# A recommendation tower on one core: sums in longer pieces, one store of the outputs, and no identity products

## The chip, the cores and the metric

The kernel runs on one core of one Trainium2 chip. The metric is the device time of one execution in microseconds. TensorE does the matrix products, VectorE, ScalarE and GpSimd the elementwise work, SyncE (SP) issues most transfers, and GpSimd issues the table gathers.

## The reference, cut to what matters

For each of 512 rows, 16 embeddings of 256 numbers are looked up, then three layers of a compressed interaction network and a small tower give one number.

```python
e = stack([tbl_f[ids[:, f]] for f in range(16)], axis=1)      # (512, 16, 256)
xk = e
for i in range(3):
    z = einsum('bfe,bge->bfge', e, xk).reshape(512, 256, 256) # channels (f, g)
    z = relu(einsum('bce,oc->boe', z, Ws[i]) + bs[i][None, :, None])
    z = sum(z, axis=-1)                                       # (512, 16)
    outs.append(z); xk = broadcast z over e
h = concatenate([outs, dense_ctx], axis=1)                    # (512, 64)
h = relu(h @ W_top1 + b_top1); h = relu(h @ W_top2 + b_top2)
y = h @ W_top3                                                # (512, 1)
```

## The kernel before, in words

The 512 rows are cut into 16 tiles of 32 rows (`NU`), and these into four quarters of four tiles (`PC`, `NK`), `LAST` being the fourth quarter. A tile goes through the engines in stages, and every engine works on several tiles at once; the program of each engine is written out by hand and ordered by semaphores.

- GpSimd gathers the tile's embeddings with four indirect DMAs (L362), two tiles ahead. The gathers of tile n wait until TensorE has transposed tile n-2, since they share a buffer. From tile 2 on GpSimd also makes a part of the pairwise products (`multiply`, L344), and this waits until TensorE has contracted tile n-2 (`y_ready`), since the product buffer `PR` has two places.
- TensorE transposes the tile into PSUM (`transpose`, L707). ScalarE copies it to `XT` (`fill`, L409), VectorE and GpSimd multiply the pairs (L344), ScalarE makes the squares (L415).
- TensorE contracts the products with the first layer's weights (`contract`, L735, ended by L741, whose last product raises `y_ready`). It also makes `U`, the products of the embeddings with the weights of layers 2 and 3 (`layer_u`, L720).
- ScalarE sums relu of the first layer into `zz` (L436). VectorE spreads these sums over a mask (`spread_z`, L593), TensorE spreads them over the partitions (L757), VectorE multiplies with `U` (`outer`, L609), and ScalarE, in the last tiles VectorE and GpSimd too, sums the result (L448, L621, L388 to L398, L630). Sums of the first and second layer go to two halves of a row of `zz`, those of the third to `z2`.
- SP carries the sums of a quarter to the tower's input `H`: from `zz` or `z2` to DRAM (L311), a wait, and back with the partitions turned (L314). It does so for layers 1 to 3 of the first two quarters, layers 1 and 2 of the third and layer 1 of the fourth. The rest reaches `H` through TensorE (`select`, L767) and ScalarE (`read_selected`, L471).
- The tower: L774 (first hidden layer) and its relu (L461, for the last quarter L548 on ScalarE and L692 on VectorE), L781 (second) and its relu (L466), L788 (output) and a copy to `y_sb` (L476). For the first two quarters this is spread over the steps of the loop. For the last quarter the second layer is made with the rows on the partitions (L877 for the bias, L889), and VectorE multiplies it with the last weights and adds up (L695) into `y_last`, one number on each of 128 partitions.
- The end of SP's program stores the first three quarters from `y_sb` (L327), then `y_last`, 128 pieces of 4 bytes (L329), and waits for both.

A step n of TensorE's program (`step`) is in this order: the first half of the contraction of tile n-1, the spreading of tile n-2, the transpose of tile n+1, the second half of the contraction of tile n-1, `layer_u` of tile n. Steps 3 to 6 and 7 to 14 are loops. Ahead of them stand the parts that the change touches:

```python
pe.wait_ge(ident_in, 16)
keep_busy(ZB[:, 2 * P:3 * P], 10)
...
transpose(0, 0, 0)
keep_busy(ZB[:, 2 * P:3 * P], 8)
...
transpose(2, 0, 1)
layer_u(1, 1)
pe.wait_ge(z0_ready, 2)
keep_busy(Y[:, 1, 0:P], 7)
```

`keep_busy` (L792 to L795) multiplies the identity with itself; nothing reads the result.

Of the kernel before, what the change touches and what calls it, by code (L numbers as in the profile page):

```python
# [9 lines left out]
ACT = mybir.ActivationFunctionType  # L10
# [4 lines left out]
P = 128  # L15
# [55 lines left out]
FLOW = 2  # L71
# [13 lines left out]
def build(nc, table, ids, vocab, ident, mask_g, spread, sel, w0, w1l, w2l, b0row, bias,  # L85
          w1, w2, b2, w3, b2row, w3row, dense, out):
    ctx = ExitStack()
    with ctx:
        def sb(name, shape, dt=F32):
            return ctx.enter_context(nc.sbuf_tensor(name, shape, dt))  # L90
# [15 lines left out]
        U = sb("U", [P, (NS + 2) * 2 * SB * F])  # L106
        zz = sb("zz", [P, NS + 1, 2 * SB])
        z2 = sb("z2", [P, NU, SB])
# [79 lines left out]
        h1_ready = sem("h1_ready")  # L188
        h1_dve = sem("h1_dve")
        last_done = sem("last_done")  # L190
        h2_ready = sem("h2_ready")
# [46 lines left out]
        def sum_to(half):  # L238
            s, l = half
            return zz[:, s + 1, SB:2 * SB] if l == 0 else z2[:, s - 1, :]  # L240

        def sums_of(k):

            n0, n1 = PC * k, PC * (k + 1)
            return zz[:, n0:n1, 0:SB], zz[:, n0 + 1:n1 + 1, SB:2 * SB], z2[:, n0:n1, :]

# [27 lines left out]
        def output_psum(k):  # L274
            return YD[0:1, 3 * P:4 * P] if k < FLOW else T_bank[0][1][0:1, 2 * P:3 * P]

# [16 lines left out]
        def _(sp):  # L293
# [32 lines left out]
            sp.wait_ge(y_done, LAST)  # L326
            sp.dma_start(out[:, 0:PW * LAST], y_sb[:, 0:PW * LAST]).then_inc(stored, 16)  # L327
            sp.wait_ge(last_done, 1)
            sp.dma_start(out[:, PW * LAST:B].rearrange("x (n y) -> (x n) y", y=1), y_last[:]).then_inc(stored, 16)  # L329
            sp.wait_ge(stored, 32)  # L330

# [70 lines left out]
        def _(act):  # L402
# [28 lines left out]
            def sum_y(n, h):  # L431
                act.wait_ge(y_ready, 2 * n + h + 1)
                for b in range(CB):
                    y = Y[:, h, b * COLS:(b + 1) * COLS]
                    k = CB * h + b
                    last = act.activation(y, y, ACT.Relu, bias=bias2[:], scale=2.0,  # L436
                                          accum_out=zz[:, n, k:k + 1])
                last.then_inc(z0_ready, 1)
# [95 lines left out]
            sum_y(NU - 1, 1)  # L534
            read_u(NU - 1, (1,))
            relu_prod((NU - 2, 1))
            read_selected(LAST - 1, 2)
            sum_prod((NU - 1, 0))
# [5 lines left out]
            read_selected(LAST, 2)  # L544
            read_hidden2(LAST - 1, 0)
            for c in range(2):
                act.wait_ge(hidden1, 2 * LAST + 1)
                act.activation(h1_of(LAST, c), hidden1_psum(LAST, 0)[:, c, :], ACT.Relu).then_inc(h1_ready, 1)  # L548
            read_hidden2(LAST - 1, 1)
            read_output(LAST - 1)  # L550

        @block.vector
        def _(dve):
# [19 lines left out]
            dve.memset(H[0:ROWS, :], 0.0).then_inc(zeroed, 1)  # L573
            link(dve.memset(zz[:, 0, SB:2 * SB], 0.0))
            dve.wait_ge(bias_in, 16)
# [7 lines left out]
            def spread_z(s, part=None):  # L583
                b0, b1 = piece_blocks(s, part)
                if s < NU and b0 < SB:
                    dve.wait_ge(z0_ready, 2 * s + (1 if b1 == CB else 2))
                if s >= 1 and b1 > SB:
                    wait_sums(dve, (s - 1, 0))
                wait(dve, zb_ready, s if part is None and s < NU else
                     max(piece(*p) for p, (c0, c1) in zip([(NU - 3, None)] + PIECES, [(0, 2 * SB)] + PIECE_BLOCKS)  # L590
                         if c0 < b1 and b0 < c1 and piece(*p) < piece(s, part)))
                nb = b1 - b0
                dve.tensor_tensor(  # L593
                    zx[:, b0:b1, :],
                    zz[:, s, b0:b1].rearrange("q (b x) -> q b x", x=1).broadcast_to([P, nb, F]),
                    (mask_g_sb[:] if (s, part) == (NU - 1, 0) else mask_g_ps).rearrange("q (x g) -> q x g", x=1).broadcast_to([P, nb, F]),
                    ALU.mult).then_inc(zx_ready, 1)

# [89 lines left out]
            sum_prod((NU, 1))  # L688
            dve.wait_ge(weights_in, 16 * 7)
            dve.wait_ge(hidden1, 2 * LAST + 2)  # L690
            for c in range(2):
# [7 lines left out]
        def _(pe):  # L699
# [91 lines left out]

            def keep_busy(to, count):  # L792

                for _ in range(count):
                    pe.matmul(to, ident_sb[:], ident_sb[:], start=True, stop=True)  # L795

            pe.wait_ge(ident_in, 16)
            keep_busy(ZB[:, 2 * P:3 * P], 10)

# [33 lines left out]
            transpose(0, 0, 0)  # L833
            keep_busy(ZB[:, 2 * P:3 * P], 8)
            pe.wait_ge(consts_in, 16 * 5)
# [7 lines left out]
            layer_u(1, 1)  # L843
            pe.wait_ge(z0_ready, 2)
            keep_busy(Y[:, 1, 0:P], 7)
            for n in range(2, LOOP[0]):
# [35 lines left out]
            for half in range(2):  # L882
                first_hidden(LAST, half)
            for q in range(HC1):
                if q < 2:
# [4 lines left out]
            tile.then_inc(hidden2, 1)  # L890
            pe.wait_ge(h2_ready, 2 * LAST)
            outputs(LAST - 1)

# [61 lines left out]
```

## Time and profile before

| | us |
|---|---|
| median of three runs | 196.75 (196.48 to 197.52) |
| the profiled execution | 196.66 |
| its span, first to last instruction | 194.8 |
| TensorE, busy (products) | 152.9 (79%) |
| VectorE, busy | 148.5 (76%) |
| GpSimd, busy | 127.3 (65%) |
| ScalarE, busy | 122.2 (63%) |
| TensorE's granted clock, mean share of full speed | 0.944 |

PE is TensorE's products, PEld its weight loads, DVE VectorE, ACT ScalarE, POOL GpSimd, SPq the queue of SP. A product of 32-bit numbers stands in the trace as two records. Busy time doesn't say what bounds a kernel whose engines wait for each other; a row of the timeline says when an instruction starts and how long it takes, and in brackets how long its engine stood idle before it and what ended that. "remote" there is an event that the profile assigns to no engine of the core, "issue" is time in which the engine waited for nothing that the profile shows.

### The profile page before, as it was taken

The page shows a single profiled execution, that of the slowest core. Times are in us where ns is not written, and L with a number is a line of the kernel's source. Part 1 is how long each engine was busy: PE and PEld are TensorE (multiplying, and loading weights), DVE is VectorE, ACT ScalarE, POOL GpSimd, SP SyncE. Part 2 cuts the span into 40 slices and gives each one's busy share as a digit, 9 for nine tenths or more (in the row PEclk, how much of TensorE's full clock was granted, in tenths as well). Part 3 has the DMA queues.
Part 4 walks back from the last instruction along what each step waited for, and adds up shares of the span by engine and source line. Part 5 has one row for each costly group of instructions (what it writes and reads, how often), then busy time and mean ns, then how long its engine had stood idle before and what let it go on. Part 6 is the DMA issues. An engine that isn't in the chain of part 4 may idle for free.

```text
span 194.8 us, 6389 instructions
## 1 busy us (share of the span) xinstructions
PE 152.9 (79%) x2672; PEld 101.9 (52%) x2672; DVE 148.5 (76%) x141; ACT 122.2 (63%) x429; POOL 127.3 (65%) x88
## 2 busy tenths in 40 slices
PE   2867659969796999696968869778989789996920
PEld 2763248637463446363646546446646566455710
DVE  4097494948888879989897959797979699879300
ACT  2130226245695959595969678686789598988500
POOL 2776421969596959596969777777777738984000
PEclk9996979996999699999999999996999999999995
DMA  2333361030303030303031213121222100000000
GB/s 63 95 114 101 87 198 53 23 108 3 109 3 108 7 109 3 98 11 97 21 91 25 67 45 68 46 63 50 56 53 56 54 3 3 2 3 5 3 0 0
DMA packets 10671, 10.26 MB, mean 53 GB/s; under 512 B 7446, under 2 KB 8344, under 8 KB 10650
## 3 DMA queue, kind: packets, MB, share of 16 engines
q0 software_dynamic: 3072, 8.39, 15.1%
q1 hardware_dynamic: 7434, 1.58, 4.0%
q8 instruction: 14, 0.23, 0.5%
q14 instruction: 7, 0.06, 0.1%
q10 hardware_dynamic: 144, 0.00, 0.0%
HBM read 9.89 MB, written 0.08 MB: 51 GB/s over the span
## 4 chain that ended last, share of the span: by engine, by line
PE 44%; ACT 25%; issue 11%; another core or an unknown queue 7%; POOL 4%; DMA 3%; DVE 1%; SPq 0%; DVEq 0%
PE Y L735 22%; ACT prod L448 11%; ACT Y L436 6%; PE YD L720 6%; POOL X L362 4%; ACT PR L415 3%; PE ZB L757 3%; PE T L707 3%; PE Y L741 3%; ACT XT L409 2%; DMA X<-in_table,idx 1%; PE YD L781 1%; PE T L781 1%; DVE zx L593 1%
## 5 line engine op out<-in xcount | busy, mean ns | idle before, releaser
L344 DVE TENSOR_TENSOR PR<-T,XT 128x1024 f32<-128x1024 f32 (+5 forms) x70 | 103.2, 1508 | 18.3 <-ACT XT L409 9.2
L362 POOL DMA_INDIRECT X<-in_table,idx x64 | 61.7, 963 | 22.9 <-issue 15.4
L735 PE MATMUL Y<-PR,w_sb 128*32 128x272 f32 x1024 | 74.7, 421 | 2.4 <-issue 1.5
L344 POOL TENSOR_TENSOR PR<-XT 128x2048 f32<-128x2048 f32 (+1 forms) x15 | 57.7, 3852 | 26.1 <-remote 10.9
L448 ACT ACTIVATE prod<-prod,bias_sb 128x256 f32<-128x256 f32 x114 | 56.3, 500 | 0.7 <-DVE prod L609 0.7
L735 PEld LDWEIGHTS Y<-PR,w_sb 128*32 128x32 f32 x1024 | 34.0, 116 | 27.3 <-issue 6.6
L436 ACT ACTIVATE Y<-Y,bias 128x136 f32<-128x136 f32 x64 | 21.6, 337 | 32.4 <-remote 21.1
L609 DVE TENSOR_TENSOR prod<-U,ZB 128x2048 f32<-128x2048 f32 (+2 forms) x18 | 33.9, 1893 | 1.8 <-PE ZB L757 1.8
L409 ACT ACTIVATE XT<-T 128x1024 f32<-128x1024 f32 (+1 forms) x18 | 16.5, 924 | 20.3 <-issue 10.9
L720 PE MATMUL YD<-XT,w1l_sb 128*32 128x64 f32 x512 | 15.8, 229 | 11.2 <-issue 11.2
L707 PE MATMUL T<-ident_sb,X 128*128 128x128 f32 x128 | 19.5, 294 | 3.2 <-DMA X<-in_table,idx 3.2
L448 ACT ACTIVATION_READ_ACCUMULATOR prod<-prod,bias_sb 128x1 f32 x114 | 22.0, 193 | 0.0
L707 PEld LDWEIGHTS T<-ident_sb,X 128*128 128x128 f32 x128 | 17.0, 210 | 3.9 <-DMA X<-in_table,idx 3.8
L720 PEld LDWEIGHTS YD<-XT,w1l_sb 128*32 128x32 f32 x512 | 11.0, 112 | 14.6 <-issue 13.7
L415 ACT ACTIVATE PR<-XT 128x1024 f32<-128x1024 f32 x16 | 16.9, 1056 | 0.1
L741 PEld LDWEIGHTS Y<-minus_half,b0row_sb 1*32 1x32 f32 x256 | 5.2, 102 | 17.5 <-issue 17.5
L720 PE MATMUL YD<-XT,w2l_sb 128*32 128x64 f32 x480 | 12.0, 236 | 2.2 <-issue 2.2
L436 ACT ACTIVATION_READ_ACCUMULATOR Y<-Y,bias 128x1 f32 x64 | 12.7, 198 | 0.0
L593 DVE TENSOR_TENSOR zx<-zz,ZB 128x128 f32<-128x128 f32 (+2 forms) x18 | 4.9, 270 | 9.9 <-ACT prod L448 7.7
L720 PEld LDWEIGHTS YD<-XT,w2l_sb 128*32 128x32 f32 x480 | 9.9, 121 | 2.4 <-issue 2.4
L741 PE MATMUL Y<-minus_half,b0row_sb 1*32 1x32 f32 x256 | 9.3, 201 | 1.6 <-issue 1.6
L795 PE MATMUL ZB<-ident_sb 128*128 128x128 f32 x36 | 6.6, 361 | 3.7 <-DMA ident_sb<-in_ident 3.7
(74 smaller groups left out, 92.1 us busy)
## 6 DMA issues: line engine op xcount, KB each, us to landing
X<-in_table,idx POOLq DMA_INDIRECT x64
w_sb<-in_w SPq DMA_DIRECT2D x1, 512.0 KB
w_sb<-in_w SPq DMA_DIRECT2D x1, 226.0 KB
H<-sums_rows SPq DMA_DIRECT2D x9, 8.0 KB, 1.5
sel_sb<-in_sel SPq DMA_DIRECT2D x1, 128.0 KB
w3row_sb<-in_w3row SPq DMA_DIRECT2D x1, 128.0 KB
sums_rows<-zz SPq DMA_DIRECT2D x7, 8.0 KB, 3.8
ident_sb<-in_ident SPq DMA_DIRECT2D x1, 64.0 KB, 2.4
```

What stands on the lines that cost most here:

```text
L344: return eng.tensor_tensor(pr, x0.broadcast_to(shape), x1.broadcast_to(shape), ALU.mult)
L362: pool.indirect_dma_start(out=X[:, n % NV, g, :], out_offset=None, in_=table, in_offset=bass.IndirectOffsetOnAxis(ap=idx[:, NT * n + g:NT ...
L409: act.activation(x, t, ACT.Copy).then_inc(xt_ready, len(qs))
L415: act.activation(pr[:, :, PAIRS:COLS], x.rearrange("q (n f) -> q n f", f=F), ACT.Square, scale=ROOT_HALF).then_inc(squared, 1)
L436: last = act.activation(y, y, ACT.Relu, bias=bias2[:], scale=2.0, accum_out=zz[:, n, k:k + 1])
L448: last = act.activation(q, q, ACT.Relu, bias=bias_sb[:, l + 1:l + 2], accum_out=sum_to(half)[:, b:b + 1])
L593: dve.tensor_tensor(zx[:, b0:b1, :], zz[:, s, b0:b1].rearrange("q (b x) -> q b x", x=1).broadcast_to([P, nb, F]), (mask_g_sb[:] if (s, par ...
L609: dve.tensor_tensor(prod[:, s % NPR, b0:b1, :, :], stage_u(s)[:, b0:b1, :].rearrange("q b (f x) -> q b f x", x=1) .broadcast_to([P, nb, F, ...
L707: last = pe.transpose(T[:, v, h, c, :], X[:, v, 2 * h:2 * h + 2, :].rearrange("q g (e c) -> q c (g e)", c=NC) [:, c, :], ident_sb[:])
L720: last = pe.matmul(u_psum(n, l)[TR * j:TR * j + TR, :], (w1l_sb, w2l_sb)[l][:, c, :], XT[:, v, :, c, CB * F * j:CB * F * (j + 1)], start=c ...
L735: pe.matmul(Y[TR * j:TR * j + TR, h, 0:YC], w0_sb[:, c, :], PR[:, v, h, c, CB * j:CB * (j + 1), :].rearrange("q b s -> q (b s)"), start=c ...
L741: last = pe.matmul(out_d[:, :, PAIRS:COLS], b0row_sb[:], minus_half[:].rearrange("q (b f) -> q b f", b=CB), start=False, stop=True)
```

## The change

1. `zz` is laid out with the layer outermost, so that the sums of four tiles lie together in a partition: a store of them has pieces of 64 bytes instead of four of 16. VectorE's spreading of both layers then reads a pattern of four indices, and one odd piece (`(NU - 1, 1)`) is made by two instructions.
2. The second hidden layer of the third quarter is read by VectorE instead of ScalarE, and its output product goes ahead of L889. ScalarE's copy `read_selected(LAST - 1, 2)` goes ahead of `relu_prod((NU - 2, 1))`.
3. `y_last` is turned into a row by a product with the identity, next to the third quarter's outputs in PSUM; one copy of 256 numbers and one store of 512 follow.
4. The three runs of identity products (10, 8 and 7) are gone.

```diff
-        zz = sb("zz", [P, NS + 1, 2 * SB])
+        zz = sb("zz", [P, 2, NS + 1, SB])
...
-            return zz[:, n0:n1, 0:SB], zz[:, n0 + 1:n1 + 1, SB:2 * SB], z2[:, n0:n1, :]
+            return zz[:, 0, n0:n1, :], zz[:, 1, n0 + 1:n1 + 1, :], z2[:, n0:n1, :]
...
         def output_psum(k):
-            return YD[0:1, 3 * P:4 * P] if k < FLOW else T_bank[0][1][0:1, 2 * P:3 * P]
+
+            return YD[0:1, 3 * P:4 * P] if k < FLOW else T_bank[0][1][0:1, P * k:P * (k + 1)]
...
             sp.wait_ge(y_done, LAST)
-            sp.dma_start(out[:, 0:PW * LAST], y_sb[:, 0:PW * LAST]).then_inc(stored, 16)
-            sp.wait_ge(last_done, 1)
-            sp.dma_start(out[:, PW * LAST:B].rearrange("x (n y) -> (x n) y", y=1), y_last[:]).then_inc(stored, 16)
-            sp.wait_ge(stored, 32)
+            sp.dma_start(out, y_sb[:]).then_inc(stored, 16)
+            sp.wait_ge(stored, 16)
...
             read_u(NU - 1, (1,))
+            read_selected(LAST - 1, 2)
             relu_prod((NU - 2, 1))
-            read_selected(LAST - 1, 2)
             sum_prod((NU - 1, 0))
...
             read_selected(LAST, 1)
             read_selected(LAST, 2)
-            read_hidden2(LAST - 1, 0)
             for c in range(2):
                 act.wait_ge(hidden1, 2 * LAST + 1)
                 act.activation(h1_of(LAST, c), hidden1_psum(LAST, 0)[:, c, :], ACT.Relu).then_inc(h1_ready, 1)
-            read_hidden2(LAST - 1, 1)
-            read_output(LAST - 1)
+            act.wait_ge(output, LAST + 1)
+            act.activation(y_sb[:, PW * (LAST - 1):B], T_bank[0][1][0:1, P * (LAST - 1):P * (LAST + 1)], ACT.Copy)\
+                .then_inc(y_done, 1)
...
-                nb = b1 - b0
-                dve.tensor_tensor(
-                    zx[:, b0:b1, :],
-                    zz[:, s, b0:b1].rearrange("q (b x) -> q b x", x=1).broadcast_to([P, nb, F]),
...
+                mask = mask_g_sb[:] if (s, part) == (NU - 1, 0) else mask_g_ps
+                if (b0, b1) == (0, 2 * SB):
+                    shape = [P, 2, SB, F]
+                    last = dve.tensor_tensor(
+                        zx.rearrange("q (l b) g -> q l b g", l=2),
+                        zz[:, :, s, :].rearrange("q l (b x) -> q l b x", x=1).broadcast_to(shape),
+                        mask.rearrange("q (x y g) -> q x y g", x=1, y=1).broadcast_to(shape), ALU.mult)
+                else:
+                    for l in range(2):
+                        c0, c1 = max(b0, SB * l), min(b1, SB * (l + 1))
+                        if c0 < c1:
+                            last = dve.tensor_tensor(
...
             dve.wait_ge(weights_in, 16 * 7)
+            dve.wait_ge(hidden2, 2 * LAST)
+            for c in range(HC2):
+                dve.tensor_scalar(h2[:, c, :], hidden2_psum(LAST - 1, c), b2_sb[:, c:c + 1], 0.0, ALU.add,
+                                  ALU.max).then_inc(h2_dve, 1)
             dve.wait_ge(hidden1, 2 * LAST + 2)
...
-            keep_busy(ZB[:, 2 * P:3 * P], 10)
...
-            keep_busy(ZB[:, 2 * P:3 * P], 8)
...
-            pe.wait_ge(z0_ready, 2)
-            keep_busy(Y[:, 1, 0:P], 7)
...
             for half in range(2):
                 first_hidden(LAST, half)
+            pe.wait_ge(h2_dve, HC2)
+            outputs(LAST - 1)
             for q in range(HC1):
...
             tile.then_inc(hidden2, 1)
-            pe.wait_ge(h2_ready, 2 * LAST)
-            outputs(LAST - 1)
+            pe.wait_ge(last_done, 1)
+            pe.matmul(output_psum(LAST), y_last[:], ident_sb[:], start=True, stop=True).then_inc(output, 1)
```

## Rows read from the trace of the kernel before

**Rows 1.** Waits of SP's queue: us in total, times, longest us.
```profile
SPq L88 <- DMA out<-y_last: 6.9, 1, 6.9
```

**Rows 2.** Timeline, end: start us, us, engine line operation [idle before <-releaser].
```profile
182.89 0.68 PE L774 MATMUL Y<-H,w_sb 113*128 113x128 f32 x4 [0.45 <-ACT H L471]
...
183.94 1.99 PE L889 MATMUL T<-w_sb,h 128*128 128x256 f32 x8
184.13 0.49 DVE L692 TENSOR_SCALAR h<-YD 128x128 f32<-128x128 f32 x2 [2.56 <-PE YD L774]
...
185.86 0.60 PE L788 MATMUL T<-h,w_sb 128*1 128x128 f32 x4
185.97 0.42 DVE L695 SCALAR_TENSOR_TENSOR weighted<-T,w3row_sb 128x256 f32<-128x256 f32 x1 [1.35 <-PE T L889]
...
186.50 0.27 ACT L476 ACTIVATE y_sb<-T 1x128 f32<-1x128 f32 x1 [2.19 <-PE T L788]
...
187.08 0.36 SPq L329 DMA_DIRECT2D out<-y_last  x1
```

**Rows 3.** DMA issues: count, KB each, median us from issue to landing.
```profile
H<-sums_rows SPq DMA_DIRECT2D x9, 8.0 KB, 1.5
...
sums_rows<-zz SPq DMA_DIRECT2D x7, 8.0 KB, 3.8
```

**Rows 4.** Timeline, two instructions of the size of added ones.
```profile
178.31 0.38 ACT L461 ACTIVATE h<-T 128x256 f32<-128x256 f32 x1
...
178.32 0.43 PE L757 MATMUL T<-zx,spread_sb 128*128 128x64 f32 x2 [1.18 <-DVE zx L593]
```

**Rows 5.** Timeline, head.
```profile
3.65 4.64 PE L795 MATMUL ZB<-ident_sb 128*128 128x128 f32 x20 [3.65 <-DMA ident_sb<-in_ident]
...
10.56 0.75 PE L707 MATMUL T<-ident_sb,X 128*128 128x128 f32 x4 [1.42 <-DMA X<-in_table,idx]
...
11.15 1.95 PE L795 MATMUL ZB<-ident_sb 128*128 128x128 f32 x16
11.35 0.60 ACT L409 ACTIVATE XT<-T 128x512 f32<-128x512 f32 x1 [1.57 <-PE T L707]
...
15.62 0.85 PE L707 MATMUL T<-ident_sb,X 128*128 128x128 f32 x4 [1.79 <-DMA X<-in_table,idx]
...
21.01 1.08 ACT L409 ACTIVATE XT<-T 128x512 f32<-128x512 f32 x2 [7.89 <-remote]
...
21.30 0.95 POOL L362 DMA_INDIRECT X<-in_table,idx  x1 [2.50 <-remote]
...
22.12 8.35 DVE L344 TENSOR_TENSOR PR<-T,XT 128x4096 f32<-128x4096 f32 x4 [3.64 <-ACT XT L409]
...
33.14 1.83 PE L795 MATMUL Y<-ident_sb 128*128 128x128 f32 x14
...
33.44 3.71 POOL L344 TENSOR_TENSOR PR<-XT 128x2048 f32<-128x2048 f32 x1 [7.42 <-ACT XT L409]
```

**Rows 6.** Timeline, the border of steps 2 and 3.
```profile
40.40 0.26 PE L741 MATMUL Y<-minus_half,b0row_sb 1*32 1x32 f32 x8
...
43.06 0.50 PE L720 MATMUL YD<-XT,w1l_sb 128*32 128x64 f32 x19 [1.13 <-issue]
43.25 2.29 DVE L344 TENSOR_TENSOR PR<-T,XT 128x2048 f32<-128x2048 f32 x1 [2.56 <-remote]
...
43.30 3.71 POOL L344 TENSOR_TENSOR PR<-XT 128x2048 f32<-128x2048 f32 x1 [1.23 <-remote]
```

**Rows 7.** Windows: stretch, its us, busy us of five engines, granted clock, DMA share, GB/s.
```profile
16.20:19.50 3.30, 3.14 (x25) 1.20 (x24) 2.29 (x3) 0.00 (x0) 1.99 (x3) 0.50 0.30 88
...
64.20:67.20 3.00, 3.00 (x28) 1.36 (x32) 2.42 (x3) 3.00 (x15) 2.86 (x2) 0.50 0.09 3
```

**Rows 8.** Timeline of TensorE, one half contraction in each of two steps.
```profile
64.14 3.59 PE L735 MATMUL Y<-PR,w_sb 128*32 128x272 f32 x32 [0.36 <-ACT Y L436]
...
73.97 2.04 PE L735 MATMUL Y<-PR,w_sb 128*32 128x272 f32 x32
```

More of the change, by code:

```diff
@@ L189, in build @@
         h1_dve = sem("h1_dve")
+        h2_dve = sem("h2_dve")
         last_done = sem("last_done")
@@ L239, in sum_to @@
             s, l = half
-            return zz[:, s + 1, SB:2 * SB] if l == 0 else z2[:, s - 1, :]
+            return zz[:, 1, s + 1, :] if l == 0 else z2[:, s - 1, :]
         def sums_of(k):
             n0, n1 = PC * k, PC * (k + 1)
-            return zz[:, n0:n1, 0:SB], zz[:, n0 + 1:n1 + 1, SB:2 * SB], z2[:, n0:n1, :]
+            return zz[:, 0, n0:n1, :], zz[:, 1, n0 + 1:n1 + 1, :], z2[:, n0:n1, :]
         def stage_u(s):
@@ L436, in sum_y @@
                     last = act.activation(y, y, ACT.Relu, bias=bias2[:], scale=2.0,
-                                          accum_out=zz[:, n, k:k + 1])
+                                          accum_out=zz[:, 0, n, k:k + 1])
                 last.then_inc(z0_ready, 1)
@@ L573, in _ @@
             dve.memset(H[0:ROWS, :], 0.0).then_inc(zeroed, 1)
-            link(dve.memset(zz[:, 0, SB:2 * SB], 0.0))
+            link(dve.memset(zz[:, 1, 0, :], 0.0))
             dve.wait_ge(bias_in, 16)
@@ L591, in spread_z @@
                          if c0 < b1 and b0 < c1 and piece(*p) < piece(s, part)))
-                nb = b1 - b0
-                dve.tensor_tensor(
-                    zx[:, b0:b1, :],
-                    zz[:, s, b0:b1].rearrange("q (b x) -> q b x", x=1).broadcast_to([P, nb, F]),
-                    (mask_g_sb[:] if (s, part) == (NU - 1, 0) else mask_g_ps).rearrange("q (x g) -> q x g", x=1).broadcast_to([P, nb, F]),
-                    ALU.mult).then_inc(zx_ready, 1)
+                mask = mask_g_sb[:] if (s, part) == (NU - 1, 0) else mask_g_ps
[10 more added lines that the diff above has]
+                            last = dve.tensor_tensor(
+                                zx[:, c0:c1, :],
+                                zz[:, l, s, c0 - SB * l:c1 - SB * l].rearrange("q (b x) -> q b x", x=1)
+                                .broadcast_to([P, c1 - c0, F]),
+                                mask.rearrange("q (x g) -> q x g", x=1).broadcast_to([P, c1 - c0, F]),
+                                ALU.mult)
+                last.then_inc(zx_ready, 1)
             def outer(s, ls, part=None):
@@ L790, in outputs @@
                 last.then_inc(output, 1)
-            def keep_busy(to, count):
-                for _ in range(count):
-                    pe.matmul(to, ident_sb[:], ident_sb[:], start=True, stop=True)
             pe.wait_ge(ident_in, 16)
-            keep_busy(ZB[:, 2 * P:3 * P], 10)
             def step(n, v, r, k=None, part=None):
```

## The prediction

> **What bounds the kernel now.** I read the waits of SP's queue first, since the last thing on a page is what the time ends on. The kernel's last wait is for the store of `y_last`, 6.9 us [rows 1]. Its issue ends at 187.44 (187.08 + 0.36 [rows 2]), so the wait ends near 194.4, some 0.4 before the end of the span (194.8): 128 pieces of 4 bytes keep every engine waiting for 7 us after the arithmetic is over. Second, the timeline of the end [rows 2]: the last hidden layer (L889) at 183.94, the output product of the third quarter (L788) behind it, VectorE's weighted sum (185.97), ScalarE's copy (186.50). The chain here is TensorE, then VectorE for `y_last`; the product L788 runs beside that.
>
> Third, the timeline of the head [rows 5]. The reader is to compare when TensorE's product ends with when its reader starts. The second transpose of tile 0 ends at 11.31 and ScalarE starts at 11.35. After that TensorE has 16 records of identity products (11.15 to 13.1). The transposes of tile 1 end at 16.47, but ScalarE, which waits for them, starts only at 21.01 after 7.89 us idle, GpSimd's next gathers at 21.30 after 2.50 idle, VectorE at 22.12 after 3.64. So TensorE's signal comes some 4.5 us late. The same is seen in every steady step [rows 6]: the contraction ends at 40.66, its readers start at 43.25 and 43.30, and TensorE itself stands still for 1.13 us with nothing to wait for. All of this lies while GpSimd issues gathers (its idle time began at 18.80 in the head, 42.07 in the step). I read it thus: while gathers are issued, TensorE's finished records leave slowly, so each record put ahead of a signal delays the signal. That is a reading, not a row, and the forecast's second term rests on it.
>
> What sets the step is then GpSimd: products 3.7 us, four gathers, and 1.23 us for TensorE's late signal [rows 6], again and again at a distance of some 9.9 us (33.44 to 43.30 [rows 5, 6]). Whatever moves GpSimd forward in the head moves all steps.
>
> **The change part by part.** The profiled execution took 196.66 us, 0.09 under the median of the three runs; I make the sum against it.
>
> Store. `y_last` is turned by one product with the identity, copied with the third quarter's outputs (256 columns), and one row of 2 KB leaves. Before that, the third quarter's output product moves ahead of L889. On the path: L788's four records now come first, 0.60 [rows 2] (I take the whole row, though part of it overlaps); the weighted sum then ends at 186.39 + 0.60 = 186.99. The turning product is two records, 0.43 by the two-record row [rows 4]; the copy of 256 columns 0.38 by the row of that width [rows 4]; three hand-overs some 0.1. The store is issued at 187.9. The landing of one row written to memory has no row. The nearest are 1.5 us (8 KB in 64-byte pieces, the other way) and 3.8 us (512 pieces of 16 bytes, the same way) [rows 3]; I take 1.5, since one piece is nearer to few pieces. End: 187.9 + 1.5 + 0.4 = 189.8 against 194.8, **-5.0**; with 3.8 it is -2.7.
>
> Hidden layer 2 of the third quarter goes from ScalarE to VectorE: two instructions of 0.25 (0.49 for two like them, L692), before which VectorE sat idle 2.56 us [rows 2]. Covered; without that idle time they would cost 0.5. Queued behind its new wait are L692 and the weighted sum, for which TensorE waits; the wait's product ended before that idle stretch. ScalarE loses two copies and gains none. Its copy L471 moving ahead of the ReLU L457 keeps the same work before the same next instruction; at worst ScalarE waits for the selection by one such copy, 0.27 [rows 2].
>
> 64-byte pieces. Seven of nine stores of sums get four times fewer pieces. They land after 3.8 us now [rows 3]. But the hidden layer of the last quarter is let go by ScalarE's copy L471 (182.89 [rows 2]), not by the hop; and the hops of the first two quarters end with the third store, whose pieces are 64 bytes already. I take 0; up to 2.3 (3.8 - 1.5) per hop, in the last one, if ScalarE were not there. SP waits less between its two DMAs, nothing else is queued there. VectorE's spreading L593 reads a four-index pattern, and once splits in two: 0 to 0.4 (a short VectorE instruction is 0.42 [rows 2]); 0 is taken, as VectorE waits 2.56 per step for TensorE [rows 6].
>
> Identity products. Eighteen in the first two runs (20 and 16 records), seven in the third (14) [rows 5]. The first run ends where the first transposes start, and a transpose is also bound by its gather, so taking it away gives 0. The second delays tile 1's signal: without it, the readers start near 16.9 (16.47 and a slower transpose), and GpSimd's fourth set of gathers follows the third at once instead of after 2.50 us idle: 2.50 less the usual pause of 0.3 is **-2.2** for the tile-2 work behind it (VectorE's products start at 18.5 instead of 22.12, so they are not in the way; then the pause of TensorE at the end of that set ends 2.2 earlier). The third run, 1.83 us, stands directly ahead of the contraction that GpSimd needs in the next step: there GpSimd waits 1.23 for it [rows 6], and can gain no more than that, **-1.1** with a hand-over kept. What is late next is GpSimd itself: its products and gathers. Bounds: 0, if the signal is late whatever TensorE did, to -4.6 (2.5 + 1.83 + the 0.3), if GpSimd's row also falls.
>
> Clock. The tile-1 transposes now run at 1.2 GHz: 0.85 [rows 5] becomes at most twice that. It lies under the third gather set (to 18.80) and costs nothing. The first contraction ran at 0.50 of the clock already, with the products in place [rows 7].
>
> Sum: 196.66 - 5.0 - 2.2 - 1.1 = 188.36, so **188.4**.
>
> **Rivals.**
> *Head half.* The lateness in the head comes from the gathers alone, not from TensorE's records ahead. For it: the steps show it too, with no identity products [rows 6]. Against: 11.31 to 11.35 with gathers running [rows 5]. Then only the third run counts: 196.66 - 5.0 - 1.1 = 190.6.
>
> *Head nothing.* The step finds its old phase again, since GpSimd waits for the signal at the end of its gathers whatever came before: 196.66 - 5.0 = 191.7.
>
> *Slow store.* One row waits as long as 128 pieces. Against: the wait is the only one of this length in SP's list. At 6.9: 188.4 + 5.4 = 193.8; at 3.8: 190.7.
>
> *Slower: the clock.* TensorE, with no work early, stays at 1.2 GHz through the first steps. A contraction takes 3.59 us in a stretch granted 0.50 and 2.04 at full clock [rows 7, 8], so a step with two loses 3.1. Place: steps 2 to 4. Price: 3 x 3.1 = 9.3; from 191.7 that is 201.0. It decides from two such steps on (6.2 outweighs 5.0), that is, if the granted clock isn't back at 1.00 by about 47 us. Against: the clock stood at 0.50 from 16.2 on [rows 7] though identity products had run until 13.1, so the head has already paid what they are meant to save. The Trainium skill ("TensorE: Matmul & The Clock Gate", section "Why this matters for your kernels") advises to warm the engine up with matmuls and to leave no idle gaps between bursts, which speaks against this change; by that rule this rival is the outcome, while the row of the first contraction shows the products not to have done it.
>
> *Not as said.* The words say no identity products in the tail; the tail has none before, and the change adds one (`y_last`). It is counted.
>
> **How the numbers follow.** Forecast 0.52, its own range 186.4 to 190; head half 0.20; head nothing 0.12; slow store 0.09; slower by the clock 0.04; more than the forecast (below 186.4) 0.03. The range 186.4 to 191.8 takes in the first three. About 0.5% (1 us) is what a measurement of this kernel can tell from no change. All cases but the clock lie below 195.7: faster 0.94; same 0.02 for a clock loss of just one and a half steps; slower 0.04.
>
> **What would show it.** Right: SP's last wait 1 to 2 us instead of 6.9; ScalarE's fill of tile 1 in two instructions before 18, GpSimd's gathers without a break to about 24; GpSimd's product of step 2 near 31, of step 3 near 40; in the last 10 us, the last output product about 0.6 later behind the start of L889. Wrong: the fill still at 21 (head half); the step-3 product back at 42 or 43 (head nothing); a last wait over 3; a granted clock of 0.50 over two whole steps before 50.

## The result, and the profile after

The changed kernel took 195.78 us, median of ten executions (192.79 to 201.45); the kernel before, beside it on the same chips, 198.38 (196.43 to 199.75). The ratio is 0.9815 with a 95% interval of 0.9741 to 0.9889: 1.9% faster. The forecast, 188.4 against 196.75, is a ratio of 0.958. Two later comparisons of the unaltered changed kernel, in the experiments below, give 0.9804 and 0.9814. A ratio leaves out executions over 1.5% above the fastest of their kernel, among them all six executions in comparisons whose traces show the fall of the clock described below, so a ratio says little of what that fall costs; medians are over all executions.

The profiled execution took 197.72, with a span of 195.92 against 194.77. I read the end first. The waits of SP's queue and the DMA issues of the changed kernel, the rows that answer to [rows 1, 3]:

```profile
SPq L329 <- ACT y_sb L549: 15.1, 1, 15.1
SPq L316 <- DMA sums_rows<-zz: 7.5, 5, 2.2
...
SPq L88 <- DMA out<-y_sb: 0.9, 1, 0.9
```

```profile
H<-sums_rows SPq DMA_DIRECT2D x9, 8.0 KB, 2.1
...
sums_rows<-zz SPq DMA_DIRECT2D x7, 8.0 KB, 1.4
...
out<-y_sb SPq DMA_DIRECT2D x1, 2.0 KB
```

The wait for the last store fell from 6.9 to 0.9. From its issue to the end of the span there are 1.55 us (195.92 - 194.37) where there were 7.69 (194.77 - 187.08): 6.14 are gone. The 64-byte pieces land in 1.4 instead of 3.8. So the rest of the span grew by 7.29, and the timeline of the changed kernel's end, which answers to [rows 2, 4], shows most of it:

```profile
163.44 7.41 POOL L344 TENSOR_TENSOR PR<-XT 128x2048 f32<-128x2048 f32 x2 [3.65 <-PE Y L757]
...
177.26 0.64 PE L790 MATMUL YD<-H,w_sb 113*128 113x128 f32 x4
...
177.74 0.61 PE L790 MATMUL T<-H,w_sb 113*128 113x128 f32 x4
...
180.50 0.43 PE L773 MATMUL T<-zx,spread_sb 128*128 128x64 f32 x2 [2.15 <-DVE zx L603]
...
180.92 2.86 PE L797 MATMUL T<-h,w_sb 128*128 128x128 f32 x16
...
187.01 1.19 PE L790 MATMUL Y<-H,w_sb 113*128 113x128 f32 x4 [0.45 <-ACT H L471]
...
187.99 1.06 PE L790 MATMUL YD<-H,w_sb 113*128 113x128 f32 x4
...
188.98 1.01 PE L804 MATMUL T<-h,w_sb 128*1 128x128 f32 x4
...
189.92 3.11 PE L898 MATMUL T<-w_sb,h 128*128 128x256 f32 x8
193.07 0.42 DVE L711 SCALAR_TENSOR_TENSOR weighted<-T,w3row_sb 128x256 f32<-128x256 f32 x1 [3.49 <-PE T L898]
...
193.56 0.38 PE L901 MATMUL T<-ident_sb,y_last 128*1 128x128 f32 x2 [0.53 <-DVE weighted L711]
193.97 0.37 ACT L549 ACTIVATE y_sb<-T 1x256 f32<-1x256 f32 x1 [5.29 <-PE T L901]
194.37 0.26 SPq L329 DMA_DIRECT2D out<-y_sb  x1
```

The added steps cost what was forecast: turning product 0.38, copy 0.37. But the larger rows of products from 182 to 193 take half as long again or more: the last hidden layer 3.11 instead of 1.99, the hidden layers before it 1.19 and 1.06 instead of 0.68 and 0.61 [rows 2]. The window of that stretch (columns as in [rows 7]) says why: the granted clock is 0.50, 1.2 GHz.

```profile
182.00:192.00 10.00, 9.55 (x60) 7.41 (x59) 2.83 (x10) 2.07 (x8) 0.00 (x0) 0.50 0.00 0
```

I measure the tail as one stretch, from the start of GpSimd's last product (the second of the two in the first row above: 163.44 + 7.41 - 3.71 = 167.14) to the issue of the last store. It takes 27.23 here, and 22.03 in the kernel before (165.05 to 187.08). The idle time ahead of L773 is 2.15; it was 1.18 [rows 4].

Then the head, which answers to [rows 5]:

```profile
14.45 0.60 ACT L409 ACTIVATE XT<-T 128x512 f32<-128x512 f32 x1 [0.75 <-issue]
...
16.79 3.86 PE L751 MATMUL Y<-PR,w_sb 128*32 128x272 f32 x32
...
16.89 0.60 ACT L409 ACTIVATE XT<-T 128x512 f32<-128x512 f32 x1 [1.85 <-issue]
...
20.50 0.95 POOL L362 DMA_INDIRECT X<-in_table,idx  x1 [0.30 <-issue]
...
21.01 0.26 PE L736 MATMUL YD<-XT,w1l_sb 128*32 128x64 f32 x1
...
22.41 0.26 PE L736 MATMUL YD<-XT,w1l_sb 128*32 128x64 f32 x1 [1.14 <-issue]
...
23.01 0.95 POOL L362 DMA_INDIRECT X<-in_table,idx  x1 [0.30 <-issue]
...
24.53 0.27 PE L736 MATMUL YD<-XT,w1l_sb 128*32 128x64 f32 x1 [1.86 <-issue]
...
25.95 0.26 PE L736 MATMUL YD<-XT,w1l_sb 128*32 128x64 f32 x1 [1.15 <-issue]
...
26.71 0.97 PE L736 MATMUL YD<-XT,w1l_sb 128*32 128x64 f32 x26 [0.50 <-issue]
...
28.42 3.67 PE L751 MATMUL Y<-PR,w_sb 128*32 128x272 f32 x30
28.68 0.28 ACT L427 ACTIVATE U<-YD 128x128 f32<-128x128 f32 x1 [11.18 <-PE YD L736]
...
34.71 3.72 POOL L344 TENSOR_TENSOR PR<-XT 128x2048 f32<-128x2048 f32 x1 [10.75 <-ACT XT L409]
...
43.37 3.72 POOL L344 TENSOR_TENSOR PR<-XT 128x2048 f32<-128x2048 f32 x1
```

ScalarE's fill of tile 1 has come forward from 21.01 to 14.45 and 16.89, and GpSimd gathers without a break to 23.96, both as forecast. Yet TensorE has four records of products in the 5.7 us from 21.01 to 26.71, waiting for nothing that the profile shows. `U` of tile 0 is read at 28.68, no earlier than the 28.13 of before, and the product of step 2 starts at 34.71 instead of 33.44 [rows 5]. The product of step 3 is at 43.37 against 43.30 [rows 6], where I had written 40. The head gave nothing. The rows of the kernel before at the same place:

```profile
27.08 0.92 PE L720 MATMUL YD<-XT,w2l_sb 128*32 128x64 f32 x25 [1.12 <-issue]
...
27.80 3.03 PE L735 MATMUL Y<-PR,w_sb 128*32 128x272 f32 x30
28.13 0.28 ACT L427 ACTIVATE U<-YD 128x128 f32<-128x128 f32 x1 [6.04 <-PE YD L720]
```

TensorE's standstill ended at 27.08 there and ends at 26.71 here. Behind it the length of the half contraction sets the rest: in the three traces of the changed kernel `U` is read at 28.68, 28.72 and 28.69, that contraction takes 3.67, 2.69 and 3.08, and step 2 starts at 34.71, 33.78 and 34.12, each time 2.4 after the sum of the two.

The ledger of the two profiled executions: steps +2.09 (165.05 to 167.14), tail +5.20, store -6.14; sum +1.15, the difference of the spans. Of the 2.09, all but 0.24 comes in two late steps (GpSimd's products at 113.68, 124.52, 135.38; before at 113.44, 123.31, 133.13); in the first of them the granted clock is 0.50 from 113.7 to 117.1. The other traces of this kernel lose such microseconds in other steps.

### The profile page after: what moved, and what is told of

It reads as the page before. It is cut to its first block, busy times and chain, and to the rows that moved or that the text cites. A ratio compares the mean times of both kernels' runs of the same rounds, so it can differ in the third digit from the quotient of the medians.

```text
span 195.9 us, 6294 instructions
## 1 busy us (share of the span) xinstructions
PE 154.9 (79%) x2624; PEld 100.0 (51%) x2624; DVE 149.0 (76%) x144; ACT 122.2 (62%) x427; POOL 127.3 (65%) x88
## 4 chain that ended last, share of the span: by engine, by line
PE 55%; ACT 19%; issue 15%; another core or an unknown queue 4%; POOL 4%; DMA 2%; DVE 1%; DVEq 0%
PE Y L751 26%; ACT prod L448 10%; PE YD L736 8%; PE T L723 5%; ACT Y L436 4%; POOL X L362 4%; PE Y L757 3%; PE ZB L773 3%; ACT PR L415 2%; PE T L898 2%; PE YD L790 2%; PE T L797 1%; DMA X<-in_table,idx 1%; DMA vocab_sb<-in_vocab 1%
## 5 line engine op out<-in xcount | busy, mean ns | idle before, releaser
L751 PE MATMUL Y<-PR,w_sb 128*32 128x272 f32 x1024 | 77.9, 433 | 2.8 <-issue 2.1
L751 PEld LDWEIGHTS Y<-PR,w_sb 128*32 128x32 f32 x1024 | 35.5, 119 | 29.7 <-issue 10.9
L723 PE MATMUL T<-ident_sb,X 128*128 128x128 f32 x128 | 20.5, 304 | 12.1 <-DMA X<-in_table,idx 12.1
L736 PE MATMUL YD<-XT,w1l_sb 128*32 128x64 f32 x512 | 17.1, 233 | 13.4 <-issue 13.2
L723 PEld LDWEIGHTS T<-ident_sb,X 128*128 128x128 f32 x128 | 17.6, 211 | 13.0 <-issue 8.2
L757 PEld LDWEIGHTS Y<-minus_half,b0row_sb 1*32 1x32 f32 x256 | 5.7, 105 | 19.0 <-issue 19.0
L757 PE MATMUL Y<-minus_half,b0row_sb 1*32 1x32 f32 x256 | 9.8, 204 | 3.4 <-issue 3.4
L595 DVE TENSOR_TENSOR zx<-zz,ZB 128x128 f32<-128x128 f32 x13 | 3.8, 289 | 9.7 <-ACT prod L448 6.7
L427 ACT ACTIVATE U<-YD 128x128 f32<-128x128 f32 x15 | 3.9, 262 | 11.2 <-PE YD L736 11.2
```

Of the source, the lines that this page charges most:

```text
L723: last = pe.transpose(T[:, v, h, c, :], X[:, v, 2 * h:2 * h + 2, :].rearrange("q g (e c) -> q c (g e)", c=NC) [:, c, :], ident_sb[:])
L736: last = pe.matmul(u_psum(n, l)[TR * j:TR * j + TR, :], (w1l_sb, w2l_sb)[l][:, c, :], XT[:, v, :, c, CB * F * j:CB * F * (j + 1)], start=c ...
L751: pe.matmul(Y[TR * j:TR * j + TR, h, 0:YC], w0_sb[:, c, :], PR[:, v, h, c, CB * j:CB * (j + 1), :].rearrange("q b s -> q (b s)"), start=c ...
L757: last = pe.matmul(out_d[:, :, PAIRS:COLS], b0row_sb[:], minus_half[:].rearrange("q (b f) -> q b f", b=CB), start=False, stop=True)
```

## The experiments

Two questions: what holds TensorE in the head, and what the tail's clock has to do with the change. Line numbers in the edits are those of the changed kernel unless said otherwise; `keep_busy` is the old helper.

**Identity products back in the head**, at the three old places, all else as changed:

```diff
+            keep_busy(ZB[:, 2 * P:3 * P], 10)
...
             transpose(0, 0, 0)
+            keep_busy(ZB[:, 2 * P:3 * P], 8)
...
             layer_u(1, 1)
+            pe.wait_ge(z0_ready, 2)
+            keep_busy(Y[:, 1, 0:P], 7)
```

> The changed kernel with the three runs of identity products put back (10, 8 and 7), nothing else. The first forecast's theory (each product ahead of a signal delays it, so dropping them gains 3.3 us): about 3.3 us slower than the changed kernel, so near the kernel before less 5, ratio to it about 0.99. Rival (the head gains nothing without them, because the stall only moves): within 1 us of the changed kernel, ratio about 0.98. Second rival (the products keep TensorE's clock up, and the changed kernel pays for the lack): faster than the changed kernel by 1 to 2 us, ratio 0.97 to 0.975. In the profile: the fill of tile 1 back at 21 and GpSimd's product of step 2 near 33.4 (34.71 in the changed kernel).

Measured 196.0 (193.01 to 196.95), ratio 0.9841 (0.9749 to 0.9933). The late signal came back (fill of tile 1 at 21.12 after 7.80 idle, gathers after a break of 2.44), and the product of step 2 started at 34.56, where the kernel without these products has 33.78 to 34.71 in three traces. The late signal is real, and removing it is worth nothing that these runs show.

**Weights later.** SP's constant loads had come forward with the fill, and could have been what held TensorE:

```diff
-            sp.wait_ge(xt_ready, 2 * NQ)
+            sp.wait_ge(xt_ready, 3 * NQ)
```

> The changed kernel, with SP's load of the tower's weights let go by tile 2's fill (some 34 us) instead of tile 1's (17.5 us, where it now runs beside the gathers). Theory that the weights' load holds TensorE in the head: the products that stand from 20.8 to 28.3 in the changed kernel end by about 25, GpSimd's product of step 2 starts near 31.5 instead of 34.71. Rival (the gathers hold it): TensorE goes on no earlier than about 25 to 26.7, the step-2 product moves by less than 1 us.

Measured 194.59 (192.88 to 196.83), ratio 0.9769 (0.9712 to 0.9827). The loads now began at 34.16, and `U` of tile 0 was still read at 28.70: it is not the loads.

**A pause in the gathers**, so that TensorE finds the break that it had before:

```diff
             for n in range(1, POOL_FIRST + 2):
+                if n == POOL_FIRST + 1:
+                    pool.wait_ge(u_ready, 1)
                 gather(n)
```

> The changed kernel, with GpSimd's fourth set of gathers held until TensorE has ended its first U (layer_u of tile 0). Theory that TensorE stands still because gathers are issued without a break: with the break after 18.9 its first contraction and the U of tile 0 end by about 22.5 instead of 28.6, the transposes of tile 2 by about 26, GpSimd's step-2 product starts near 28 instead of 34.71, and 3 to 6 us are gained over the changed kernel (ratio to the kernel before 0.95 to 0.965). Rival (TensorE is held by something else, such as its own code or the weights): U of tile 0 still ends near 28, and the later gathers cost up to 3 us.

Measured 190.64 (187.38 to 194.48), ratio 0.9535 (0.9471 to 0.9599). The timeline of this run:

```profile
20.53 0.24 PE L738 MATMUL YD<-XT,w1l_sb 128*32 128x64 f32 x1
...
21.11 0.62 PE L738 MATMUL YD<-XT,w1l_sb 128*32 128x64 f32 x28 [0.33 <-issue]
...
22.27 0.28 ACT L429 ACTIVATE U<-YD 128x128 f32<-128x128 f32 x1 [4.53 <-PE YD L738]
...
22.50 0.95 POOL L362 DMA_INDIRECT X<-in_table,idx  x1 [3.37 <-PE YD L738]
...
30.20 3.71 POOL L344 TENSOR_TENSOR PR<-XT 128x2048 f32<-128x2048 f32 x1 [2.98 <-ACT XT L411]
...
38.83 3.73 POOL L344 TENSOR_TENSOR PR<-XT 128x2048 f32<-128x2048 f32 x1
```

GpSimd stands still for 3.37 us, and its product of step 2 starts 4.5 earlier. `U` is read 6.4 earlier. TensorE, busy with its contraction until the first of these rows, stands still for just 0.33 ahead of the 28 records at 21.11 (the row of gathers ended at 19.12). What held TensorE was the row of gathers.

**Half the pause**, between the second and third gather of tile 3:

```diff
                 for g in range(NT):
+                    if (n, g) == (POOL_FIRST + 1, 2):
+                        pool.wait_ge(u_ready, 1)
                     pool.indirect_dma_start(
```

> The changed kernel with the pause between the second and the third gather of tile 3 instead of ahead of the first. If TensorE is held as long as gathers are being issued, and let go about 1 us behind the last of a row, then the row now ends near 21.4, U ends near 23.5 to 24.5, and the step-2 product starts near 31 to 32, between 30.2 (whole pause) and 34.7 (none). If the row has to be broken ahead of tile 3 to matter, 34 to 35.

One execution, 195.56. Timeline:

```profile
20.50 0.95 POOL L364 DMA_INDIRECT X<-in_table,idx  x1 [0.30 <-issue]
...
23.83 0.99 PE L738 MATMUL YD<-XT,w1l_sb 128*32 128x64 f32 x27 [1.18 <-issue]
...
25.82 0.28 ACT L429 ACTIVATE U<-YD 128x128 f32<-128x128 f32 x1 [8.29 <-PE YD L738]
...
26.06 0.95 POOL L364 DMA_INDIRECT X<-in_table,idx  x1 [4.60 <-PE YD L738]
...
32.09 3.71 POOL L344 TENSOR_TENSOR PR<-XT 128x2048 f32<-128x2048 f32 x1 [3.82 <-ACT XT L411]
```

The row of gathers ends at 21.45, TensorE is let go at 23.83, the product of step 2 starts at 32.09: between the two others, so the length of the row sets it, by one trace of each. The release came 2.4 us behind the row, not 1 as I had written, and `U` was read at 25.82, later than the 23.5 to 24.5 expected.

**Old order on ScalarE** (relu_prod, then read_selected), all else as changed:

```diff
-            read_selected(LAST - 1, 2)
             relu_prod((NU - 2, 1))
+            read_selected(LAST - 1, 2)
```

> The changed kernel with ScalarE's two instructions in their old order (the relu of the products before the copy of the selected sums). Theory that the new order gives TensorE one long idle stretch in the tail (2.15 us before the last spreading, against 1.18 before) and so lets its clock fall to 0.5 there: the idle stretch is back at about 1.2 us, the last 12 us are granted full clock, and the time is 1 to 2 us shorter than the changed kernel's. Rival (the fall is a matter of where the clock's moment lies in a run, or of what stands earlier): idle stretch shorter, time the same within 1 us, a clock of 0.5 in the tail in some profiles all the same.

Measured 194.51 (192.08 to 196.52), ratio 0.9817 (0.9759 to 0.9875). The idle time ahead of the last spreading is 1.18 again and the tail stretch 22.86, but the median is hardly better: 194.59 with the new order and later weights on the same chip. The traced execution, 194.84, lost time in its steps (product of tile 15 at 168.63 instead of 167.14).

**The store part alone:** products back in the head and the old order; what is left is the store, the turned row, hidden layer 2 on VectorE and the pieces.

> The changed kernel with the three runs of identity products put back and with ScalarE's old order of read_selected and relu_prod; what is left of the change is the one store, the turned row, hidden layer 2 on VectorE and the 64-byte pieces. My theory: the store is worth 6.1, the longer path ahead of it costs 0.8, the pieces nothing: 5.3 below the kernel before, 192.6, ratio 0.973, and the tail keeps its clock. Rival: the pieces shorten a hop that somebody waits for (up to 2.3 more), then below 191. Other rival: the tail's clock falls here too and eats 4.4 of it, then 197.

Measured 192.74 (191.47 to 198.63), ratio 0.9728 (0.9667 to 0.9789): 5.4 of 196.75, where the forecast had 5.0. By its ratio the store part alone is no slower than the whole change; the two intervals overlap. Its one profiled execution was the 198.63; the clock stood at 0.50 from 179.5 to 193.1 and the tail stretch was 28.16, with the old order. So the order is not the only way to this fall.

**The pieces alone**, on the kernel before (the diff of `zz`, `sums_of` and `spread_z`):

> The kernel before with only the new layout of the sums (64-byte pieces, VectorE's spreading with four indices, the one split in two). By the forecast nobody waits for these stores, so the time is that of the kernel before within 0.5% and the landing of the sums falls from 3.8 to near 1.4 us. If somebody does wait: up to 2.3 less. If the four-index spreading or the split costs on VectorE's path: up to 0.4 per step, 0.5 to 2 us more.

Measured 197.64 (196.44 to 204.18), ratio 0.9988 (0.9942 to 1.0034). The landing fell from 3.8 to 1.4; nobody waits for it, and the four-index pattern costs nothing that can be measured.

**Products in the tail's idle time:**

```diff
+            keep_busy(Y[:, 1, 0:P], 6)
             spread_rows(NU)
             pe.wait_ge(h1_ready, 2 * LAST)
```

> The changed kernel with six products of the identity put into TensorE's idle time ahead of the last spreading (L773), nothing else. If the 4.4 us of the tail come from the granted clock falling because of that idle time (2.15 us), then the clock stays at 1.00 behind it, the stretch from GpSimd's last product (167.14 in the changed kernel) to the issue of the store takes 22.9 instead of 27.2, and the median is near 193 (the lower end of what the changed kernel showed, 192.8) instead of 195.8. If the fall has to do with the last tile's contractions or with chance, the stretch is 27.2 in the profile again and the median 195 to 196. The products themselves must cost nothing: 6 by 0.13 at full clock is under 1.6 even at the slow level, and the spreading waits 2.15 for VectorE.

Measured 192.78 (191.61 to 196.37), ratio 0.9714 (0.9654 to 0.9774), tail stretch 22.86. Once more, beside the unaltered changed kernel and the head with its products:

> The changed kernel itself, unaltered, as the measure for the three beside it on one chip. If its tail is exposed to the clock's fall in about half of its executions, they spread over 192.5 to 197.5 in two groups some 3 to 4 apart. If the fall in its first profile was a stray, nearly all lie near 193.

> The changed kernel with six identity products ahead of the last spreading, as in the earlier run of it, beside the unaltered one. If the products keep the clock up in the tail, the median is 2 to 3 below that of the unaltered kernel (near 193) and few executions lie above 195.5. If not, the two agree within 1.

> As the one before it, with the three runs of identity products of the head put back, so that the head's part of the change is measured with the tail held. My forecast priced their removal at 3.3; if that were right, this one is 3.3 slower than the one before it. What I now hold: the removal only moves the same wait of TensorE from one place to another, so the two agree within 0.7, and GpSimd's product of step 2 starts within 0.5 of 34.7 in both.

Unaltered 194.54 (193.42 to 197.63; two of six at 197.3 and 197.6, the others below 195), ratio 0.9804 (0.9765 to 0.9843); with tail products 193.63 (190.98 to 195.69), 0.9742 (0.9688 to 0.9797); with head products too 192.30 (192.08 to 198.99), 0.9718 (0.9688 to 0.9749). The tail products gave 0.9 and not the 2 to 3 expected, and the two intervals overlap. The head products make no difference clear of the noise between the last two (their intervals overlap; the medians are 1.3 apart, where I had written 0.7). The product of step 2 starts at 33.38 and 33.90, half a microsecond apart, though both ahead of the 34.2 to 35.2 that I had written. In the repeat, TensorE's timeline (its lines stand 6 lower) shows the products in the gap (six take 1.50, twice the 6 by 0.13 that I had written) and full speed behind it:

```profile
175.38 0.61 PE L790 MATMUL T<-H,w_sb 113*128 113x128 f32 x4
...
175.83 1.50 PE L811 MATMUL Y<-ident_sb 128*128 128x128 f32 x12
...
178.14 0.43 PE L773 MATMUL T<-zx,spread_sb 128*128 128x64 f32 x2 [0.81 <-DVE zx L603]
...
178.57 2.05 PE L797 MATMUL T<-h,w_sb 128*128 128x128 f32 x16
...
184.29 1.99 PE L904 MATMUL T<-w_sb,h 128*128 128x256 f32 x8
```

**Order alone**, on the kernel before, and the changed kernel a third time beside it:

> The kernel before with one edit: ScalarE reads the selection (read_selected) ahead of relu_prod. If this order joins two idle times of TensorE ahead of the last spreading into one of 2.15 us and the clock then falls behind it, the profile shows the idle time of 2.15 and, in most executions, a last stretch of 24 to 26.4 instead of 22.0, and the median lies 1 to 3 above that of the kernel before. If the fall has another origin, 22.0 and the time of the kernel before within 0.5%; the edit gains nothing in either case, as the spreading waits for VectorE.

> The changed kernel, unaltered, as the measure for the other two on one chip: median 194 to 196, ratio near 0.98; the last stretch above 24 if its tail falls in this trace too (so far in two of two), 22.9 if not.

Order alone: 202.36 (196.94 to 204.29, six executions; four lay above 201) where the kernel before had 197.77 (196.62 to 202.85), and too few of them agree for a ratio. Its traced execution, the fastest, has the idle time that was expected and no fall behind it (tail stretch 22.11), so what the others lost stands in no trace:

```profile
179.04 0.43 PE L757 MATMUL T<-zx,spread_sb 128*128 128x64 f32 x2 [2.21 <-DVE zx L593]
...
179.46 2.05 PE L781 MATMUL T<-h,w_sb 128*128 128x128 f32 x16
```

The changed kernel: 195.70 (192.24 to 197.48), ratio 0.9814 (0.9736 to 0.9892), tail stretch 27.25.

A second trace of the kernel before, to see whether its tail falls as well:

> The kernel before, unaltered, for a second trace. If the fall of the clock in the tail belongs to the change, the stretch from GpSimd's last product to the issue of the last store takes 22.0 again and the granted clock is 1.00 in it. If it comes to every version in some executions, it may show here, with up to 26.4.

197.11, tail stretch 22.03, no fall. All twenty traces, by the idle time of TensorE ahead of the last spreading:

| idle there | traces | clock fell in the tail in | tail stretch where it fell |
|---|---|---|---|
| 1.18 (old order) | 6 | 1 | 28.16 |
| 2.14 to 2.21 (new order) | 8 | 6 | 24.31 to 27.29 |
| 0.29 to 0.81 (products in it) | 6 | 0 | |

The 1.18 rows have another 0.67 to 0.74 us of idle time ahead of the hidden layer L790; the new order joins the two. That the joined idle time brings the fall is what the traces make likely. But the head has a part that the table hides. Of the twelve traces without identity products in the head, all six with the new order and nothing in the gap fell, and none of the six with the old order or products in the gap. Of the eight with identity products in the head one fell, the store part alone, and neither of the two with the new order and nothing in the gap. Why products some 150 us earlier would matter no trace tells. So it isn't settled: medians and ratio with the old order (0.9817) are those of the changed kernel, and the timing of the order alone has no interval.

**Both mended.** Pause and old order; pause and six tail products; pause with head products and tail products; pause, old order and four tail products:

> The changed kernel with both: GpSimd waits for TensorE's first U (u_ready) ahead of the gathers of tile 3, and ScalarE keeps its old order of read_selected and relu_prod. If the gathers hold TensorE in the head and the reorder opens the idle time in which the clock falls in the tail, the two are separate and add: GpSimd's product of step 2 near 30.2, the stretch from its last product to the issue of the store 22.9, median near 187. If the order is without effect on the clock, 190.6 as with the pause alone.

> The changed kernel with the pause of GpSimd ahead of the gathers of tile 3 and six identity products of TensorE ahead of the last spreading, ScalarE's new order kept. By my theory it is the shortest: product of step 2 near 30.2, last stretch 22.9 or up to 0.5 less (the new order ends hidden layer 1 earlier), median near 187 with little scatter. If the products don't hold the clock, 190.6.

> Pause of GpSimd ahead of the gathers of tile 3, the three runs of identity products in the head, six products in the tail. If the unbroken gathers alone set the head, the pause works with the products in place too: step-2 product within 1.5 of 30.5 and a median 2 to 4 below the kernel without pause. If the pause needs the products gone (because they stand ahead of the first U in TensorE's order), the step-2 product is at 33 or later and the time is that of the kernel without pause.

> The changed kernel with the pause of GpSimd, ScalarE's old order and four identity products ahead of the last spreading (they fill 1.0 of the 1.18 idle there; 0.68 stays ahead of the hidden layer). Expected the same as with the pause and six products: tail stretch 22.9 at full clock, median 187 to 190, ratio near 0.95.

| | median (range) | ratio, interval | product of step 2 | tail stretch |
|---|---|---|---|---|
| pause, old order | 189.34 (187.61 to 198.18) | 0.9535, 0.9465 to 0.9605 | 30.12 | 22.80 |
| pause, 6 products | 189.77 (187.39 to 194.54) | 0.9496, 0.9423 to 0.9568 | 30.47 | 22.84 |
| pause, head kept, 6 products | 190.51 (189.05 to 193.17) | 0.9607, 0.9559 to 0.9655 | 30.94 | 22.84 |
| pause, old order, 4 products | 188.16 (188.03 to 191.15) | 0.9535, 0.9490 to 0.9580 | 30.21 | 22.78 |

All four beat both kernels. By ratio none of them is clear of the pause alone (0.9535, product of step 2 at 30.20, tail stretch 27.29), so what mending the tail adds is not shown. The last one lay between 188.0 and 188.8 in five of six executions, beside 195.70 for the changed kernel on the same chip. The medians of the first two are 2 to 3 above what I expected. The third row shows that the pause works with the identity products in place: 0.9607 against 0.9718 without it on one chip, intervals apart.

## Why the prediction was wrong, step by step

**Store: right.** Forecast -5.0, alone -5.4 (4.2 to 6.6 by its interval). Its two parts: issue to end 6.14 less, where 7.69 to 1.9 was forecast (5.8; the landing of one row was taken as 1.5, and SP waited 0.9); and the path ahead of the issue 0.82 longer at full clock (22.85 with the head kept, 22.03 before), just the forecast's 187.08 to 187.9.

**64-byte pieces: right**, 0.9988. **Hidden layer 2 on VectorE: right**; the weighted sum still waits for TensorE, now 3.49, and 1.96 at full clock with the head kept.

**Second run of identity products, -2.2: this step failed.** Its first half came true: the late signal went, the fill came forward by 6.6 us for its first half, the gathers lost their break of 2.50. The failure is the sentence that the pause of TensorE at the end of that set then ends 2.2 earlier. It ended 0.4 earlier (26.71 for 27.08). The break was not only GpSimd's loss; it was the time in which TensorE got its work out. With eight gathers in an unbroken row TensorE is held until that row is over, `U` of tile 0 is no earlier, and the second contraction and the transposes of tile 2, which GpSimd needs, stand behind it. I had read in [rows 6] that gathers slow TensorE and had used it for what was queued ahead of one signal; I did not use it for TensorE's next work. With a pause of 3.37 in place of the lost 2.50, the product of step 2 starts at 30.20 and that of step 3 at 38.83, near the 31 and 40 of the forecast.

**Third run, -1.1: right in size, and eaten.** Steps 2 to 3 are 8.66 apart (34.71 to 43.37) where they were 9.86, -1.20. The later start of step 2, +1.27, took that away: 0.55 of it is the later `U`, 0.64 the longer half contraction (3.67 against 3.03). In the two other traces of the changed kernel step 2 is 0.34 and 0.68 later than 33.44 and step 3 0.86 and 0.52 earlier than 43.30, but by step 4 the three stand at 53.33, 53.34 and 52.83, where the kernel before has 53.27 (53.73 in its second trace). Of the rivals, *head nothing* (191.7) had the right amount for the head; its mechanism, GpSimd waiting for the signal at the end of its gathers, was the neighbour of the true one: TensorE waits for that end.

**ScalarE's order, at most 0.27: likely the second step that failed, which isn't shown.** It is costed by ScalarE's time alone. It moves the hidden layer of the third quarter forward, past which nobody gets earlier, as L773 waits for VectorE (180.50); it only joins TensorE's idle times. By [rows 4] I had the 1.18 and didn't ask what TensorE's idle time is worth.

**Clock: wrong place.** My slower rival put the loss into steps 2 to 4. Ahead of them the two half contractions of the head take 3.86 and 3.67, about as long as one in a stretch granted 0.50 (3.59 [rows 7, 8]) and not the 2.02 of the next one, though the profile's granted clock reads 1.00 there; the first one stood in a stretch granted 0.50 before as well [rows 7]. The large loss came at the end: 27.23 - 22.85 = 4.4 in the profiled execution, at a granted clock of 0.50. The Trainium skill ("TensorE: Matmul & The Clock Gate", section "Why this matters for your kernels") advises to leave no long idle gaps between bursts of matmuls. The tail agrees in direction: behind an idle time of 2.14 to 2.21 the clock fell in 6 of 8 traces, and in none of 6 with products in it. The Trainium skill's advice in the same section to warm up with matmuls showed no gain clear of the noise in the head: 0.9742 without and 0.9718 with products, intervals overlapping.

The sum in ratios: store alone 0.9728, the whole change 0.9815. So head and order together come to +1.7 (0.0087 of 196.75) in place of -3.3; as the two intervals overlap and the chips differ, what is above 0 of it is not shown. The -3.3, a ratio lower by 0.0168, is ruled out on one chip, with 0.9742 without and 0.9718 with the head's products. In the chances, the cases other than the clock add up to 0.96, where I had put faster at 0.94.

## What to carry to other kernels

When an engine's wait is removed, ask what the other engines did in that wait: here GpSimd's idle 2.5 us was the time in which TensorE got its work out, and filling it with gathers gained nothing, while a wait put back on purpose gained 1 to 3%. Price a reorder also by the idle time that it leaves on other engines, not only by the instructions that it moves; here TensorE's clock fell behind such an idle time in 6 of 8 traces. And cost a last store by its pieces: 128 of them kept the queue for 6.9 us, one row for 0.9.

## What the runs showed of the hardware

While GpSimd issues indirect gathers (0.95 us each, 0.30 apart), TensorE gets some products out and then almost none: four records between 21.01 and 26.71 in the changed kernel. It was let go 2.8 us behind the end of the row's last gather there (23.96 to 26.71) and 2.4 with half the pause (21.45 to 23.83). With the whole pause it stands still in the next row again (25.77 to 28.25 but for four records in the trace of the pause). The profile calls this "issue"; by which resource the gathers do it no run here tells. The Trainium skill ("Runtime: NRT & Kernel Launch", section "Instruction fetch mechanics") says that each engine's sequencer fetches its program in blocks by a DMA queue of its own. A fetch held up behind the gathers would be a natural cause, but the trace of the changed kernel speaks against it: from 0 to 28.2 us no packet of an instruction queue moves, and TensorE goes on at 26.71, ahead of the first (16 KB, between 28.2 and 28.6).
